# A graph attention kernel: target logits of the second attention spread over rows by transfers through HBM instead of by GpSimd and an fp32 matmul

## The diff under test

In the 31 chunks of the loop, `diagonal2` and `spread2` are gone. SP writes the two columns of target logits to a 2x128 buffer in HBM as soon as they are done, and reads them back with two transfers, one for each half of the partitions, that give each of its 64 rows the 2x64 values of that half's batches, straight into `attn2` in SBUF. These transfers stand between the transfers of the first attention's logits on the same queue: f_mid written, target logits written, f2 read, target logits read, f1 read. `scores2` adds the row's own logit to `attn2` in SBUF rather than to PSUM, and moves from v = 4 to v = 5, exp from v = 5 to 6, `normalise2` from v = 6 to 7; `transpose_attn2` stays at v = 8. The last chunk keeps the diagonal block and the matmul.

```diff
                 sp.wait_ge(f_cols_done, c)
                 sp.dma_start(f_mid, f_cols[:, :]).then_inc(f_out, 16)
 
-            def f_from_memory(c):
+            def f2_from_memory(c):
                 sp.wait_ge(f_out, c * 16)
                 for b, rows in enumerate(both_halves):
                     f2_rows = f_by_batch[b, :, NH:2 * NH, :].rearrange("a r n -> a (r n)")
                     sp.dma_start(attn[rows, 0, :, :, :].rearrange("p a h n -> p a (h n)"),
                                  f2_rows.partition_broadcast(N)).then_inc(f2_in, 16)
+
+            def f1_from_memory(c):
                 for b, rows in enumerate(both_halves):
                     for p in range(CP):
                         sp.dma_start(logits[rows, p, 0:NH], f_by_batch[b, p, 0:NH, :].rearrange("r n -> n r"),
                                      allow_slow_non_contiguous=True).then_inc(f1_in, 16)
+
+            def logits2_to_memory(c):
+                sp.wait_ge(logits2_done, c + 1)
+                sp.dma_start(l_mid.rearrange("a n -> n a"), logits2[:, 1, :], allow_slow_non_contiguous=True)\
+                    .then_inc(l_out, 16)
+
+            def logits2_from_memory(c):
+                sp.wait_ge(l_out, (c + 1) * 16)
+                for b, rows in enumerate(both_halves):
+                    sp.dma_start(attn2[rows, :, :], l_by_batch[b].partition_broadcast(N)).then_inc(l_in, 16)
 
             def tail(c, p):
                 sp.wait_ge(o_elu, c * CP + p + 1)
...
                     if first:
                         load_x(1, 1)
                     f_to_memory(c + 1)
-                    f_from_memory(c + 1)
+                if not first:
+                    logits2_to_memory(c - 1)
+                if not last:
+                    f2_from_memory(c + 1)
+                if not first:
+                    logits2_from_memory(c - 1)
+                if not last:
+                    f1_from_memory(c + 1)
                     if has_second(c):
                         load_x_t_next(c + 2)
                     if not first:
...
                 if CP - 1 in pairs:
                     last.then_inc(t_done, 1)
 
-            def spread2(c, in_loop):
-                pe.wait_ge(diag2_done, c + 1)
-                if in_loop:
-                    pe.wait_ge(g_lo_done, (c + 2) * GQ)
-                else:
-                    after(pe, o_elu, c * CP)
+            def spread2_last():
+                pe.wait_ge(diag2_done, 1)
+                pe.wait_ge(o_elu, LAST * CP)
                 mm(x_ps[1][:, 0:P], same_batch.bitcast(F32), attn2[:, :, :], start=True, stop=True)\
                     .then_inc(spread2_ps, 1)
 
             def transpose_attn2(c):
                 pe.wait_ge(attn2_done, c + 1)
+                after(pe, o_elu, c * CP)
                 for p in range(CP):
                     last = transpose(x_ps[1][:, p * P:(p + 1) * P], attn2_bd[:, p, :], ident[:, :])
                 last.then_inc(attn2_t_ps, 1)
...
                             head(c, v, range(p * FT // CP, (p + 1) * FT // CP))
                             add_out(c, par, v - LAG, False, (p,))
                     if not first:
-                        if v == 3:
-                            spread2(c - 1, True)
                         if v == 8:
                             transpose_attn2(c - 1)
                         if v == 10:
...
                 zeroth, second = first_of(c), isinstance(c, int) and c == 1
                 for dt in range(DT):
                     if zeroth and dt == 3:
-                        spread2(LAST, False)
+                        spread2_last()
                     if second and dt == 1:
                         attend2(LAST, 0)
                     if second and dt == 3:
...
                         if v == 2:
                             act.wait_ge(logits2_done, c)
                             t_round(c - 1, 1 - par, 0)
-                        if v == 5:
+                        if v == 6:
                             exps2(c - 1)
                         if v == 9:
                             attn2_t_round(c - 1)
...
                     dve.wait_ge(t_done, (c + 1) * TILES)
                     dve.wait_ge(a_row_in, 16)
                     after(dve, mid_out, c * CP * 16)
-                    after(dve, diag2_done, c)
                 base = c * (2 * CP - 1 + 6)
                 for k in (2 * p, 2 * p + 1):
                     j = k % 2
...
             def scores2(c):
                 base = c * (2 * CP - 1 + 6) + 2 * CP - 1
                 sc, flat = attn2[:, :, :], attn2[:, :, :].rearrange("p a n -> p (a n)")
-                dve.wait_ge(spread2_ps, c + 1)
+                at_end = isinstance(c, int) and c == LAST
+                if at_end:
+                    dve.wait_ge(spread2_ps, 1)
+                else:
+                    dve.wait_ge(l_in, (c + 1) * 32)
                 dve.wait_ge(logits2_done, c + 1)
-                tt(sc, x_ps[1][:, 0:P].rearrange("p (a n) -> p a n", a=CP),
-                   logits2[:, 0, :].unsqueeze(2).to_broadcast([P, CP, N]), ALU.add).then_inc(tail_step, 1)
+                spread = x_ps[1][:, 0:P].rearrange("p (a n) -> p a n", a=CP) if at_end else sc
+                tt(sc, spread, logits2[:, 0, :].unsqueeze(2).to_broadcast([P, CP, N]), ALU.add).then_inc(tail_step, 1)
                 dve.wait_ge(tail_step, base + 1)
                 stt(flat, flat, ALPHA, flat, ALU.mult, ALU.max).then_inc(tail_step, 1)
                 dve.wait_ge(tail_step, base + 2)
...
                             logits2_of(c - 1, 1 - par, v)
                         if v == 3:
                             t_rest(c - 1, 1 - par, 0)
-                        if v == 4:
+                        if v == 5:
                             scores2(c - 1)
-                        if v == 6:
+                        if v == 7:
                             normalise2(c - 1)
                         if v == 9:
                             attn2_t_rest(c - 1)
...
                 tt(x_lo[:, p, :], x_raw[:, :], x_hi[:, p, :].bitcast(F32), ALU.subtract).then_inc(x_lo_done, 1)
                 pool.wait_ge(x_lo_done, n + 1)
 
-            def diagonal2(c):
-                pool.wait_ge(logits2_done, c + 1)
-                after(pool, attn2_done, c)
+            def diagonal2_last():
+                pool.wait_ge(logits2_done, CHUNKS)
+                pool.wait_ge(attn2_done, LAST)
                 tt(attn2[:, :, :], logits2[:, 1, :].unsqueeze(2).to_broadcast([P, CP, N]),
                    node_ident[:, :].unsqueeze(1).to_broadcast([P, CP, N]), ALU.mult).then_inc(diag2_done, 1)
 
...
                         .then_inc(h_lo_done, 1)
                     if first and v < 2 * FT:
                         head_rest(2 * FT + v)
-                    if v == 1 and not first:
-                        diagonal2(c - 1)
                     if not last:
                         if v in (2, 8):
                             pool.wait_ge(h_lo_done, c * TILES + v + 1)
...
                     tt(hid_lo[:, dt, :], hid[:, dt % 2, :], hid_hi[:, dt, :].bitcast(F32), ALU.subtract)\
                         .then_inc(hid_lo_done, 1)
                     if first_of(c) and dt == 0:
-                        diagonal2(LAST)
+                        diagonal2_last()
                 sums(c, par, turn)
 
 
```

More of the change, by code:

```diff
@@ L20, with build @@
 import numpy as np
-def build(nc, x, x_t, adj, w_heads, w_heads_t, a_heads, w_out, a_out, w1, b1, w2, b2, gamma, beta, mid, f_mid, out):
+def build(nc, x, x_t, adj, w_heads, w_heads_t, a_heads, w_out, a_out, w1, b1, w2, b2, gamma, beta, mid, f_mid, l_mid, out):
     import concourse.bass as bass
@@ L184, in build @@
         x_in, x_t_in, mid_out = sem("x_in"), sem("x_t_in"), sem("mid_out")
+        l_out, l_in = sem("l_out"), sem("l_in")
         x_t_next_in, f_out, f1_in, f2_in = sem("x_t_next_in"), sem("f_out"), sem("f1_in"), sem("f2_in")
@@ L282, in build @@
         has_second = lambda c: not isinstance(c, int) or c + 2 < CHUNKS
+        l_by_batch = l_mid.rearrange("a (b n) -> b a n", b=2)
         f_by_batch = f_mid.rearrange("(a b r) n -> b a r n", a=CP, b=2)
@@ L1389 @@
     f_mid = nc.dram_tensor("f_mid", (128, nodes), mybir.dt.float32, kind="Internal").ap()
-    build(nc, *args, mid, f_mid, out)
+    l_mid = nc.dram_tensor("l_mid", (2, 128), mybir.dt.float32, kind="Internal").ap()
+    build(nc, *args, mid, f_mid, l_mid, out)
     r = run(nc, [arrays], core_ids=[0])
```

## The computation

```python
def _gat_heads(x, adj, W, a):
    Wh = jnp.einsum('bnf,hfo->bhno', x, W)
    f1 = jnp.einsum('bhno,ho->bhn', Wh, a[:, :O])
    f2 = jnp.einsum('bhno,ho->bhn', Wh, a[:, O:])
    e = f1[:, :, :, None] + f2[:, :, None, :]
    e = jnp.where(e > 0, e, LEAKY_ALPHA * e)
    e = jnp.where(adj[None, None] > 0, e, NEG_INF)
    attn = jax.nn.softmax(e, axis=-1)
    return jnp.einsum('bhnm,bhmo->bhno', attn, Wh)
h = jax.nn.elu(_gat_heads(enc_inputs, adj, W_heads, a_heads))
h = jnp.transpose(h, (0, 2, 1, 3)).reshape(B, N, -1)
out = jax.nn.elu(_gat_heads(h, adj, W_out[None], a_out[None])[:, 0])
ffn = jnp.maximum(out @ w1 + b1, 0.0) @ w2 + b2
y = ffn + out          # then a layer norm, x + that, and a second layer norm
```

## The kernel as it stood

| what | before |
|---|---|
| time, median of 3 (lowest to highest) | 2096.22 us (2095.25 to 2096.6) |
| the profiled execution: its time, its span | 2096.82 us, 2095.0 us |
| PE, DVE, ACT, POOL busy in the span | 98%, 68%, 45%, 37% |
| granted TensorE clock, mean | 0.999 |
| share of the chain that ended last: PE | 96% |
| 700 to 747 us: PE, DVE, ACT, POOL busy | 47.00, 31.72, 20.64, 13.61 us |
| same stretch: share of the DMA engines, traffic | 0.15, 40 GB/s |
| `spread2` in PE's records: L545 | 64 records in 32 calls, 103.6 to 1704.0 us |
| chunk shown below: last PE piece ahead of `transpose_attn2` (chain) | starts 739.94 us, 0.23 us long |

### Profiler output for the unedited kernel

The page is one execution under the profiler, slowest core; times in us unless marked ns, Lnnn a source line. Parts: engine busy times, 40 slices in busy tenths (PEclk is TensorE's granted clock), DMA queues, the critical chain, the costliest instruction groups (busy, mean ns, idle before and its releaser), DMA issues.

```text
span 2095.0 us, 43798 instructions
## 1 busy us (share of the span) xinstructions
PE 2058.5 (98%) x14895; PEld 1841.4 (88%) x14895; DVE 1414.6 (68%) x3097; ACT 952.1 (45%) x2223; POOL 785.2 (37%) x892
## 2 busy tenths in 40 slices
PE   5999999999999999999999999999999999999997
PEld 4888888888888888888888888888888889999997
DVE  4766666666666666666666666666666578888887
ACT  4544444444444444444444444444444445555554
POOL 3522222222222222222222222222222247777766
PEclk9999999999999999999999999999999999999999
DMA  7111111111111111111111111111110124344342
GB/s 288 28 38 38 37 37 37 36 36 38 40 39 38 39 36 36 36 36 36 36 36 36 36 36 36 36 36 36 36 36 27 68 81 146 124 134 137 121 147 93
DMA packets 109798, 126.56 MB, mean 60 GB/s; under 512 B 44864, under 2 KB 52928, under 8 KB 109760
## 3 DMA queue, kind: packets, MB, share of 16 engines
q1 hardware_dynamic: 109760, 126.06, 19.8%
HBM read 91.45 MB, written 34.57 MB: 60 GB/s over the span
## 4 chain that ended last, share of the span: by engine, by line
PE 96%; DVE 1%; POOL 1%; issue 1%; DMA 1%; ACT 0%; SPq 0%; POOLq 0%; DVEq 0%; ACTq 0%
PE h_ps L519 12%; PE t_ps L533 12%; PE h_ps L520 12%; PE h_ps L521 12%; PE t_ps L534 11%; PE t_ps L535 11%; PE h_ps L619 3%; PE h_ps L621 3%; PE h_ps L620 3%; PE t_ps L633 3%; PE t_ps L634 2%; PE t_ps L635 2%; PE x_ps L500 2%; PE t_ps L500 1%; PE h_ps L500 1%; PE x_ps L437 1%
## 5 line engine op out<-in xcount | busy, mean ns | idle before, releaser
L1288 POOL TENSOR_TENSOR h_lo<-h_full,h_hi 128x256 fp32r<-128x256 f32 x512 | 383.4, 749 | 1142.4 <-ACT h_hi L811 1137.6
L519 PE MATMUL h_ps<-g_hi,wh_hi 128*128 128x256 f32 x2048 | 590.6, 288 | 1.5 <-DVE g_lo L1025 0.8
L521 PE MATMUL h_ps<-g_hi,wh_lo 128*128 128x256 f32 x2048 | 578.3, 282 | 0.0
L520 PE MATMUL h_ps<-g_lo,wh_hi 128*128 128x256 f32 x2048 | 577.7, 282 | 0.0
L1100 DVE TENSOR_SCALAR h_full<-h_full 128x256 f32<-128x256 f32 x512 | 175.9, 344 | 459.5 <-ACT h_full L780 456.5
L780 ACT ACTIVATE h_full<-h_ps 128x256 f32<-128x256 f32 x512 | 196.0, 383 | 521.3 <-PE h_ps L521 518.5
L519 PEld LDWEIGHTS h_ps<-g_hi,wh_hi 128*128 128x128 f32 x2048 | 388.3, 190 | 39.7 <-DVE h_full L1102 1.2
L520 PEld LDWEIGHTS h_ps<-g_lo,wh_hi 128*128 128x128 f32 x2048 | 388.2, 190 | 29.5
L533 PE MATMUL t_ps<-wo_hi,h_hi 128*128 128x512 f32 x1024 | 412.1, 402 | 0.0
L534 PE MATMUL t_ps<-wo_lo,h_hi 128*128 128x512 f32 x1024 | 405.6, 396 | 0.0
L535 PE MATMUL t_ps<-wo_hi,h_lo 128*128 128x512 f32 x1024 | 398.9, 390 | 0.0
(11 more groups left out here) (169 smaller groups left out, 3335.3 us busy)
## 6 DMA issues: line engine op xcount, KB each, us to landing
mid<-o_buf SPq DMA_DIRECT2D x64, 256.0 KB, 2.0
o_in<-mid SPq DMA_DIRECT2D x32, 512.0 KB, 3.7
x_again<-in_x SPq DMA_DIRECT2D x32, 512.0 KB, 5.2
out<-res SPq DMA_DIRECT2D x64, 256.0 KB, 5.2
x_t_next<-in_x_t SPq DMA_DIRECT2D x62, 256.0 KB, 2.8
x_raw<-in_x SPq DMA_DIRECT2D x62, 256.0 KB, 2.9
attn<-f_mid SPq DMA_DIRECT2D x62, 128.0 KB, 4.2
wt_raw<-in_w_heads_t SPq DMA_DIRECT2D x4, 1024.0 KB, 9.2
```

The source lines that it names most:

```text
L519: mm(to, w_hi, g_hi[:, h, ft, :], start=ft == 0, stop=False)
L520: mm(to, w_hi, g_lo[:, h, ft, :], start=False, stop=False)
L521: last = mm(to, w_lo, g_hi[:, h, ft, :], start=False, stop=ft == FT - 1)
L1288: tt(h_lo[:, v % RING, :], h_full[:, v % RING, :], h_hi[:, v % RING, :].bitcast(F32), ALU.subtract)\
```

## A guess before measuring

The prediction took TensorE to bound the kernel. Removing the fp32 matmul, 0.22 us in each of 31 chunks, gives 6.8 us, with no new wait of TensorE: 2089.4 us, range 2086.5 to 2097.

## On the chip

New time over old: 1.0415, so slower.

| | before | after |
|---|---|---|
| time, median (lowest to highest) | 2096.4 us (2094.98 to 2096.75), 6 runs | 2182.57 us (2180.76 to 2185.62), 6 runs |
| ratio, 95% interval | | 1.0415 (1.0402 to 1.0428) |
| span of the profiled run, mean granted clock | 2095.0 us, 0.999 | 2181.7 us, 0.994 |
| share of PE in the chain that ended last | 96% | 64% |

The account below looks back on a forecast made before the run.

Parts of the forecast that it names:

- What bounds the kernel and what the matmul is worth: In the loop, TensorE is always busy; removing the fp32 matmul of `spread2` saves 0.22 us per chunk, 6.8 us in 31.
- the removed block of GpSimd: GpSimd's block, removed by the change, was taken to be off the path, so no gain was counted for it.
- The landing of the write: On the SP queue, logits ready at 724.0 us: the write should land near 727 us, 2.9 us after issue.
- The slack: At the scores, v = 5: reads land near 731 us, VectorE comes at 732.2 us, about 1 us to spare.
- the way to the other side: Write and reads some 2 us longer; TensorE waits about 0.7 us in each of 31 chunks, near 2111 us; slower: 0.14.
- f1 only a little later: Reads of f1 start about 1.7 us later than at 726.45 us, land near 733.7 us; VectorE wants them at 735 us.

## Looking back

### Why the prediction was wrong

- **What bounds the kernel and what the matmul is worth: right.** TensorE had no gap in the loop of the kernel before, and taking the fp32 matmul (0.22 us by the distance of equal steps) out of 31 chunks was forecast to give 6.8 us, 2089.4 us. With the same round trip through HBM, but the two logits of a partition written as one piece of 8 bytes, the kernel took 2089.27 us against 2095.63 us before, ratio 0.9971 (0.9961 to 0.998), a gain of 6.4 us. Nothing more came back for the removed block of GpSimd, which was forecast to be off the path.
- **The landing of the write: this step failed, and it is the main cause.** The forecast took 2.9 us from issue to landing for the write of the target logits, from the nearest transfers of 4-byte pieces; but these were reads out of HBM into SBUF. The write into HBM took 7.8 us in the median. (The kernel before had no write of packed 4-byte pieces at this place to read it from: its write of 32 KB on the same queue landed after 1.4 us.) In the chunk looked at, the sync engine issues the reads of the target logits only 8.1 us after the write, and VectorE stands 4.3 us at the scores; the reads land after 3.8 us in the median, against 2.9 us forecast, and VectorE's wait comes to 137.0 us over the kernel. TensorE's weight loads wait 97.9 us for VectorE's results where they waited 1.2 us before, close to the 86 us of the loss and the 7 us of the gain together. With the write done only in the first chunk the kernel took 2093.13 us, and with it kept and waited for in each chunk, but its pieces laid 64 bytes apart (the reads still fetched the first chunk's values), 2093.2 us: the same 256 pieces then land after 1.6 us. Both still hold one packed write, whose wait costs TensorE about 3 us.
- **Why the write is slow: pieces packed beside each other in HBM.** In four writes added to the kernel before, with nothing issued behind them before they landed, the same 256 pieces took 8.7 us from issue to landing (behind a load of 256 KB, whose traffic is in that time), the pieces 64 bytes apart 1.9 us, and 128 pieces of 4 bytes in 512 bytes, with nothing ahead either, 7.5 us. Neither the number of pieces nor their size alone does it. The DMA engines are done with the pieces early: in the changed kernel the last of them has passed at 757.2 us, 1.2 us after the issue, while the write is reported landed at 764.1 us; of a write of the 128 pieces nothing moved after the first 1.1 us of 7.8 us, with no other transfer on the DMA engines. The Trainium skill, page "DMA: Bandwidth & Descriptors", section "Specifications", says that below 512 bytes the DMA engine reads, modifies and writes. No run here shows that step itself, and pieces of 4 bytes, far below that size, were fast as long as they lay apart. The same page, section "Anatomy of one DMA — SWDGE (gpsimd) path", describes transfers that GpSimd issues and says of their completion that it "can cause a surprisingly long delay especially when the write target is HBM". The write here is issued by the sync engine, and its trace agrees in kind: 6.9 of its 8.0 us come after its last piece has gone through the DMA engines. But the write with its pieces apart also goes to HBM and landed after 1.6 us, so the target alone does not cause the delay.
- **The slack: right in kind, and the way to the other side was named but priced too low.** The forecast had about 1 us to spare at the scores, and as its other case a wait of TensorE once the values came 2 us late: 0.7 us in each chunk, 2111 us. It had the values 7 us after the logits were ready (724 to 731 us); in the chunk looked at they came after 12.2 us (756.0 to 768.2 us), 5 us later, and TensorE lost about 3 us in each chunk (93 us over 31), at two places: first at the ELU of tile v = 6, then at the transposes. The chance for this side, 0.14, was too small for a step that rested on rows of transfers in the other direction.
- **f1 only a little later: this failed too, by the same write.** The forecast had the reads of f1 start 1.7 us later than before and land at 733.7 us, ahead of their use at 735 us. Counted from the same logits they landed at 738.5 us, since they stand in the queue behind the wait for the write; VectorE hardly waits for them (1.0 us over the kernel) only because it is late itself. With the write in pieces of 8 bytes they start 4.2 us after the logits are ready, as forecast (724.0 to 728.2 us). With the reads of f1 issued ahead of those of the target logits the kernel took 2289.65 us, since the write then landed later still and VectorE waited 229.3 us in all at the scores: moving them forward is no cure. How the 86 us split between the two late arrivals was not measured; the write causes both.

What stays open is how large the neighbourhood is in which pieces hurt each other, and what happens in it: spacings between packed and 64 bytes were not tried. Nor is it shown whether the packed pieces of 8 bytes are faster because they are wider or because there are only half as many in the same bytes.

### What to carry to other kernels

Price a small transfer by a row of the same direction and the same packing. Many 4-byte pieces written side by side into HBM can land several times later than a write of 32 KB; make each piece wider or lay the pieces apart before judging a round trip. When a loop has in-order engines, put the time at which a transferred value must be there beside the landing, because a wait of a side engine goes on to the bounding engine as soon as the slack between them is used up.

### What the runs showed of the hardware

- Landing of writes from SBUF into HBM of 1 KB or less: 256 pieces of 4 bytes packed 7.8 us among other work and 8.7 us behind a load of 256 KB; 128 of 4 bytes packed 7.5 us alone; 128 of 8 bytes packed 2.9 us among other work and 4.4 us behind a load of 256 KB; 256 of 4 bytes 64 bytes apart 1.6 to 1.9 us.
- A packed write keeps its landing open long after the DMA engines are done with its pieces: by 6.7 us with nothing else on them, by 6.9 us with the reads of f2 behind it.
- Transfers issued behind a slow write make it slower: with four reads of 256 4-byte pieces each added ahead of its landing the next issue came 9.7 instead of 8.1 us after it. The reads of f2 behind it suffer as well: 6.2 us instead of the 4.2 us before and with the pieces apart.
- In one stand of TensorE of 4.27 us the granted clock fell to 0.50 and stayed there for nearly 5 us of work after it; stands of 1.50 and 0.96 us, four microseconds apart, left it at 1.00. Over the whole changed kernel the mean clock was 0.994, against 0.999 before. In the kernel with f1 read first, the mean clock fell to 0.962, so a part of its 107 us is this.
